# A two-layer graph network on one core: edge loads, first gathers and index load placed in earlier stages, four gathers per layer left out

**Profiler page.** One profiled execution on the slowest core, in us unless ns is written; L12 is line 12 of the kernel. 1 busy time (PEld: TensorE's weight loads), 2 busy tenths in 40 slices (PEclk: granted clock), 3 DMA queues, 4 the chain that ended last, 5 costly groups with the idle time before them and its releaser, 6 DMA issues. The chain is left out here.

```text
span 4755.0 us, 106823 instructions
## 1 busy us (share of the span) xinstructions
PE 3374.1 (71%) x20905; PEld 2956.5 (62%) x20906; DVE 3590.3 (76%) x14554; ACT 2371.6 (50%) x6569; POOL 3187.1 (67%) x3375
## 2 busy tenths in 40 slices
PE   5542566666666666666664678888888888888887
PEld 4431556655555556555553667777777777777775
DVE  8996667777777777777776678777777777777775
ACT  2210323333333333333332657777777777777775
POOL 0002777777777777777774777777777777777773
PEclk9655777777777777777777989999999999999997
DMA  3102445555555555555554444444444444444442
GB/s 112 49 26 58 143 135 145 148 147 147 148 148 148 148 148 148 147 148 146 148 148 110 115 106 112 115 115 115 115 114 115 115 115 115 115 115 114 114 114 56
DMA packets 597769, 575.24 MB, mean 121 GB/s; under 512 B 320718, under 2 KB 463060, under 8 KB 597629
## 3 DMA queue, kind: packets, MB, share of 16 engines
q0 software_dynamic: 133952, 329.07, 25.9%
q1 hardware_dynamic: 463676, 244.70, 18.9%
HBM read 536.60 MB, written 43.09 MB: 122 GB/s over the span
## 5 line engine op out<-in xcount | busy, mean ns | idle before, releaser
L1743 POOL DMA_INDIRECT crows<-c,gather_index x1664 | 1582.7, 951 | 511.1 <-issue 507.0
L1224 POOL DMA_INDIRECT bxrows<-bx,gather_index x1664 | 1575.0, 947 | 507.1 <-issue 502.2
L1260 PE MATMUL scattered<-bxrows,hotw 128*128 128x129 f32 x3328 | 670.5, 369 | 553.8 <-DVE hotw L1428 552.4
L1260 PEld LDWEIGHTS scattered<-bxrows,hotw 128*128 128x128 f32 x3328 | 585.7, 265 | 629.5 <-DVE acc L1425 462.5
L1776 PE MATMUL pre<-w1e,efT 128*128 128x129 f32 x3328 | 682.3, 288 | 158.1 <-DVE h L1984 148.8
L1425 DVE TENSOR_TENSOR acc<-acc,scattered 128x129 f32 x1664 | 466.1, 280 | 328.1 <-ACT mask L1332 321.6
L1249 PE MATMUL pre<-near,hotT 128*128 x3328 | 561.5, 338 | 214.7 <-DVE h L1402 180.1
L1249 PEld LDWEIGHTS pre<-near,hotT 128*128 128x128 f32 x3328 | 526.9, 248 | 264.1 <-issue 260.0
L1778 PE MATMUL pre<-near,hotT 128*128 x3328 | 665.2, 283 | 0.0
L1776 PEld LDWEIGHTS pre<-w1e,efT 128*128 128x128 f32 x3328 | 530.9, 201 | 184.1 <-DVE h L1984 156.4
L1428 DVE SCALAR_TENSOR_TENSOR hotw<-row_bank,places,mask 128x128 f32<-128x128 f32 x1664 | 571.8, 344 | 2.4 <-ACT mask L1332 2.2
(11 more groups left out here) (293 smaller groups left out, 5295.4 us busy)
## 6 DMA issues: line engine op xcount, KB each, us to landing
spread<-place_rows SPq DMA_DIRECT2D x416, 256.0 KB, 3.7
ef<-in_edge_attr SPq DMA_DIRECT2D x1664, 32.0 KB
bxrows<-bx,gather_index POOLq DMA_INDIRECT x1664
crows<-c,gather_index POOLq DMA_INDIRECT x1664
x_turned<-x1T SPq DMA_DIRECT2D x98, 64.0 KB
g_xT<-x_turned SPq DMA_DIRECT2D x98, 64.0 KB
x_a<-in_x SPq DMA_DIRECT2D x97, 64.0 KB
x_b<-in_x SPq DMA_DIRECT2D x97, 64.0 KB
```

Of the source, the lines that this page charges most:

```text
L1224: pool.indirect_dma_start(out=bx[q][:, k, 0:2 * D], out_offset=None, in_=s.bx[:, :], in_offset=bass.IndirectOffsetOnAxis(ap=s.index[:, g * ...
L1260: last = nc.tensor.matmul(out[:, third, at:at + W], hotw[v % 2][:, k, :], bx[v][:, k, D:D + W], start=True, stop=True)
L1743: pool.indirect_dma_start(out=crows[q][:, k, 0:D], out_offset=None, in_=s.c[:, :], in_offset=bass.IndirectOffsetOnAxis(ap=s.index[:, g * G ...
```

**Old kernel.**

| What | Before |
|---|---|
| median of 3 runs | 4762.82 us |
| the profiled execution's own time | 4756.81 us |
| its span in the trace | 4755.0 us |
| busy: TensorE / VectorE / ScalarE / GpSimd | 3374.1 / 3590.3 / 2371.6 / 3187.1 us |
| mean granted TensorE clock | 0.837 |
| layer 1's gathers (L1743), busy, mean of one, idle before them | 1582.7 us, 951 ns, 511.1 us (507.0 of it "issue") |
| chain that ended last: those gathers / issue | 33% / 11% of the span |

**Computes.**

```python
def layer0(x, edge_index, W1, b1, W2, b2, Wl, bl):
    row, col = edge_index[0], edge_index[1]
    xc, xn = x[row], x[col]
    h = relu(xc @ W1[:d] + xn @ W1[d:] + b1)
    mask = sigmoid(h @ W2 + b2)[:, 0]
    w = mask / (segment_sum(mask, row, n)[row] + 1e-09)
    agg = segment_sum(w[:, None] * xn, row, n)
    out = where((deg > 0)[:, None], 0.5 * x + 0.5 * agg, x)
    return relu(out @ Wl + bl)

def layer1(x, edge_indices, edge_features, ...):
    src, dst = edge_indices[0], edge_indices[1]
    h = concat([x[src], x[dst], edge_features], 1) @ W1 + b1
    h = relu(layernorm(h) * ln_g + ln_b)
    messages = (h @ W2 + b2) * sigmoid(edge_features @ gate_w + gate_b)
    agg = segment_sum(messages, dst, n)
    return gru(agg, x)                      # W_ih, W_hh

x = layernorm(x + layer0(x, stack([src, dst]), ...))
x = layernorm(x + layer1(x, stack([src, dst]), edge_attr_64, ...))
```

**Modification.** The loads of the edges start in the constants stage. The gathers of layer 0's first two groups are issued at the end of the schedule stage, into buffers that outlive it; layer 0 loads its first spread row first and drops some waits. The last group of each layer gathers 4 steps and not 8. Layer 1's gather indices are loaded into `gather_index` by layer 0, once all its gathers are in, and no more by layer 1. The last pairs of layer 0 use two buffers for `c`.

```diff
+NEVER = STEPS - (CHUNKS + TILES - 1)
...
 def constants_stage(nc, s, ins):
...
+        @block.sync
+        def _(sp):
+            sp.wait_ge(s.next_clear, 1)
+            for there, name in ((s.src_i, "src"), (s.dst_i, "dst")):
+                load_edges(sp, there, ins[name], 0, s.edges_in)
+            load_edges(sp, s.dst_next, ins["dst"], 1, s.next_in)
...
         @block.vector
         def _(dve):
+            dve.memset(s.src_i[:, MAIN:WIDE], LOW)
+            dve.memset(s.dst_i[:, MAIN:WIDE], 0)
+            dve.memset(s.dst_next[:, MAIN:WIDE], LOW).then_inc(s.next_clear, 1)
+            dve.memset(s.falls[:, :], 0.0)
...
 # preparation
-                sp.wait_ge(next_clear, 1)
-                for there, name in ((src_i, "src"), (dst_i, "dst")):
-                    load_edges(sp, there, ins[name], 0, edges_in)
-                load_edges(sp, dst_next, ins["dst"], 1, next_in)
...
-                dve.memset(src_i[:, MAIN:WIDE], LOW)
-                dve.memset(dst_i[:, MAIN:WIDE], 0)
-                dve.memset(dst_next[:, MAIN:WIDE], LOW)
-                dve.memset(s.falls[:, :], 0.0).then_inc(next_clear, 1)
...
+EARLY = 2
+def gathered_steps(g):
+    return G - NEVER if g == GROUPS - 1 else G
+
+def gather_rows(nc, s, there, g, done):
+    for k in range(gathered_steps(g)):
+        nc.gpsimd.indirect_dma_start(
+            out=there[:, k, 0:2 * D], out_offset=None, in_=s.bx[:, :],
+            in_offset=bass.IndirectOffsetOnAxis(ap=s.index[:, g * G + k:g * G + k + 1], axis=0),
+        ).then_inc(done, 16)
...
 # schedule, GpSimd: before and behind its own gathers
+                for q in range(EARLY):
+                    nc.gpsimd.memset(s.first_rows[q][:, :, 2 * D:2 * D + 1], 1.0).then_inc(s.ones_up, 1)
...
+                pool.wait_ge(made[0], 1)
+                for g in range(EARLY):
+                    gather_rows(nc, s, s.first_rows[g], g, s.bx_in[g])
...
 # layer 0
-        bx = [sb(f"bxrows{q}", [P, G, 2 * D + 1], F32) for q in range(R)]
+        bx = s.first_rows + [sb(f"bxrows{q}", [P, G, 2 * D + 1], F32) for q in range(EARLY, R)]
...
+        c_other = sb("c_rows_other", [P, 2, D], F32)
+        def c_of(i):
+            return c_other if isinstance(i, int) and i >= C_ALONE and (i - C_ALONE) % 2 == 0 else c
+        def c_free(i):
+            return (i if not isinstance(i, int) or i < C_ALONE else max(i - 1, C_ALONE - 1)) * 32
...
+                load_spread(0, 0)
                 sp.dma_start(tile_of[:, :], s.tile_of[0][:, :]).then_inc(steps_in, 16)
                 sp.dma_start(tile_order[:, :], s.tile_order[0][:, :]).then_inc(steps_in, 16)
-                for q in range(R):
+                for q in range(1, R):
                     load_spread(q, q)
...
                 def nodes(g, q, o):
+                    if isinstance(g, int) and g == GROUPS:
+                        for p in range(R):
+                            sp.wait_ge(rows_in[p], 16 * STEPS // R - (16 * NEVER if p == R - 1 else 0))
+                        sp.dma_start(s.index[:, :], s.index1[:, :]).then_inc(s.index_in, 16)
...
-                for g in range(GROUPS):
+                for g in range(EARLY, GROUPS):
...
             @block.tensor
             def _(pe):
-                pe.wait_ge(zeroed, R + 1)
+                pe.wait_ge(s.ones_up, R)
...
             @block.scalar
             def _(act):
-                act.wait_ge(w_in, 64)
                 act.wait_ge(steps_in, 32)
-                act.wait_ge(zeroed, R + 1)
...
-                            dve.wait_ge(c_out, j * 32)
+                            dve.wait_ge(c_out, c_free(j))
...
 # layer 1
-                sp.dma_start(s.index[:, :], s.index1[:, :]).then_inc(index_in, 16)
...
-                    for k in range(G):
+                    for k in range(gathered_steps(g)):
...
 # program: one storage for layer 0's first two and layer 1's four row buffers
+        front = sb("front_rows", [P, R * G * (D + 1)], F32)
+        rows_at = lambda q, w: front[:, q * G * w:(q + 1) * G * w].rearrange("p (k d) -> p k d", d=w)
+        s.first_rows, s.crows = [rows_at(q, 2 * D + 1) for q in range(EARLY)], [rows_at(q, D + 1) for q in range(R)]
```

More of the change, by code:

```diff
@@ L40 @@
 GROUPS = STEPS // G
+NEVER = STEPS - (CHUNKS + TILES - 1)
+assert 0 <= NEVER < G
 BODIES = GROUPS // R
@@ L424, in prepare_stage @@
         key_rows = sb("key_rows", [P, UNITS, P], F32)
-        src_i = sb("src_i", [P, WIDE], I32)
-        dst_i = sb("dst_i", [P, WIDE], I32)
+        src_i, dst_i, dst_next = s.src_i, s.dst_i, s.dst_next
         dkey = sb("dkey", [P, WIDE], I32)
-        dst_next = sb("dst_next", [P, WIDE], I32)
         padkey = sb("padkey", [P, P], I32)
@@ L439, in prepare_stage @@
             nc, s, ins, ctx, turn)
-        edges_in, w_in, x_pad = sem("edges_in"), sem("w_in"), sem("x_pad")
+        edges_in, next_in, w_in, x_pad = s.edges_in, s.next_in, sem("w_in"), sem("x_pad")
         x_in = [sem(f"x_in{i}") for i in range(4)]
@@ L445, in prepare_stage @@
         dkey_made, keys_out = sem("dkey_made"), sem("keys_out")
-        next_clear, next_in = sem("next_clear"), sem("next_in")
         xT_made, xT_evac, ab_made, ab_evac = sem("xT_made"), sem("xT_evac"), sem("ab_made"), sem("ab_evac")
@@ L1015 @@
 START = 19
+C_ALONE = -(-(GROUPS - START - 11) // R)
 FILL = 9
@@ L1048, in pair_at, with never @@
     return i
+def never(g):
+    return isinstance(g, int) and g == GROUPS
 def later(i, n):
@@ L1092, in layer0_stage @@
         spread_in = [sem(f"spread_in{q}") for q in range(R)]
-        rows_in = [sem(f"bx_in{q}") for q in range(R)]
+        rows_in = s.bx_in
         hotT_made, pre_made, pre_used, dotted = sem("hotT_made"), sem("pre_made"), sem("pre_used"), sem("dotted")
@@ L1207, in nodes @@
                         sp.sem_inc(sp_go, 1)
-                        store_rows(i, s.c, c, c_out)
+                        store_rows(i, s.c, c_of(i), c_out)
                 loop_slots(sp, steps, nodes, LAST)
@@ L1215, in _ @@
             def _(pool):
-                for q in range(R):
-                    nc.gpsimd.memset(bx[q][:, :, 2 * D:2 * D + 1], 1.0).then_inc(zeroed, 1)
-                for g in range(GROUPS):
+                for q in range(EARLY, R):
+                    nc.gpsimd.memset(bx[q][:, :, 2 * D:2 * D + 1], 1.0).then_inc(s.ones_up, 1)
+                for g in range(EARLY, GROUPS):
                     q = g % R
@@ L1222, in _ @@
                         pool.wait_ge(scattered, 3 * (g - R) + 3)
-                    for k in range(G):
[L1224 to L1227, removed]
+                    gather_rows(nc, s, bx[q], g, rows_in[q])
                 pool.wait_ge(mixed_made, PAIRS - 1)
@@ L1321, in steps @@
                         act.wait_ge(dotted, g)
+                        if not used(g, 2):
+                            act.wait_ge(w_in, 64)
                         if used(g, 3):
@@ L1389, in _ @@
                 dve.wait_ge(steps_in, 32)
-                dve.wait_ge(zeroed, R + 1)
+                dve.wait_ge(zeroed, 1)
                 def steps(g, q, o):
@@ L1395, in steps @@
                     if has(g, 1):
-                        dve.wait_ge(rows_in[v], o * (16 * G) + (0 if q == 0 else 16 * G))
+                        dve.wait_ge(rows_in[v], o * (16 * G) + (0 if q == 0 else 16 * G) - (16 * NEVER if never(g) else 0))
                         if used(g, 2):
@@ L1480, in nodes @@
                         if later(j, 1):
-                            dve.wait_ge(c_out, j * 32)
+                            dve.wait_ge(c_out, c_free(j))
                         dve.sem_inc(dve_go, 1)
-                        dve.tensor_tensor(c[:, :, :], cd_ps[:, :, 0:D],
+                        dve.tensor_tensor(c_of(j)[:, :, :], cd_ps[:, :, 0:D],
                                           bias[:, 1:2, :].to_broadcast([P, 2, D]), ALU.add).then_inc(c_made, 1)
@@ L1570, in layer1_stage @@
         spread = [sb(f"spread1_{q}", [P, G * P], BF16) for q in range(2)]
-        crows = [sb(f"crows{q}", [P, G, W], F32) for q in range(R)]
+        crows = s.crows
         ef = [sb(f"ef{q}", [P, G, DE], F32) for q in range(R)]
@@ L1610, in layer1_stage @@
         floored = sem("floored")
-        index_in = sem("index_in")
+        index_in = s.index_in
         spread_in = [sem(f"spread1_in{q}") for q in range(2)]
@@ L1973, in steps @@
                         p1 = (q - 1) % R
-                        dve.wait_ge(rows_in[p1], o * (16 * G) + (0 if q == 0 else 16 * G))
+                        dve.wait_ge(rows_in[p1], o * (16 * G) + (0 if q == 0 else 16 * G) - (16 * NEVER if never(g) else 0))
                         if used(g, 3):
@@ L2113, in program @@
         s.const_i, s.const_f = sem("const_i"), sem("const_f")
+        s.index_in = sem("index_in")
         s.keys0 = nc.dram_tensor("keys0", (STEPS, P), I32).ap()
@@ L2129, in program @@
         s.plain_rows = nc.dram_tensor("plain_rows", (1, 10 * D), F32).ap()
+        front = sb("front_rows", [P, R * G * (D + 1)], F32)
```

(11 more changed lines are left out.)

**Estimate beforehand.** The prediction took GpSimd's issue of gathers, 1.25 us each, to pace both layers. Its terms, 5 + 15 + 5.7 + 4.1 + 2 = 31.8 us, gave 4731 us, between 4722 and 4744.

**Outcome.** Change in run time: -0.57%.

The changed kernel takes 4734.05 us (median of 16 runs, 4730.84 to 4771.46) and the kernel before, on the same chip, 4763.15 us (16 runs): 29.1 us less by these medians, and by the means of all runs a ratio of 0.9943 (95% interval 0.992 to 0.9966).

The account below looks back on a forecast made before the run.

Parts of the forecast that it names:

- Gathers set the pace: Both layers: GpSimd issuing gathers paces them, 947 ns busy and about 0.30 us of issue, 1.25 us in all.
- dearer gathers: Both layers, strongest slower ending: moved buffers or transfers beside them make gathers 1% dearer, costing 41 us, ending near 4772 us.
- VectorE take over the pace: Layer 0, milder slower ending: VectorE soon sets the pace, most of the 15 us is given back, about 4744 us.
- Edge loads: Preparation: VectorE's 7.39 us wait for edges goes, but it then reaches the weights' work ahead of their loads; 5 us won.
- First gathers: Before layer 0: sixteen gathers fill GpSimd's 19.70 us idle gap; the fifth group's first gather comes near 499, not 515; 15 us.
- Four gathers fewer: Each layer's last group: VectorE gains only its wait for that group, 2.09 and 3.61 us, 5.7 together.
- Index ahead of time: Layer 1's start: loading the gather index ahead of time saves 4.10 us.
- A second buffer for c: Removes a wait of 4.55 us, most of which hides behind the matmul that makes c; 2 us counted.

**Why the prediction was right.**

I forecast 4731 us, 31.8 us less than the 4762.8 us on hand; measured are 4734.05 us, 29.1 us less. The main cause is what was named first: both layers run at the pace of GpSimd's gathers, 1.25 us each, so the time falls by as much as that stream starts earlier. The 33rd gather of layer 0, the first that needs a buffer back, comes 18.4 us earlier, and the lead is still there, to 0.1 us, at layer 0's last gather (23.4 us, with the 5.0 us of four gathers left out).

- **Gathers set the pace: right.** One costs 945 to 951 ns busy after the change and 947 to 951 ns before. The slower ending that I feared, dearer gathers, did not come, nor did VectorE take over the pace.
- **Edge loads, 5 us: too small.** I took off 2 us for a wait of VectorE for the weights, which did not come: their loads start earlier as well (VectorE reaches that work at 20.93 us, without a wait). The gain is 8.5 us where the gather index is made. With the edge loads alone put back, the points of the timeline from there on are 7.9 to 8.3 us later, and the median is 8 to 9 us longer.
- **First gathers, 15 us: too large.** I expected them to hold the barrier up by 2 us; it is 7.4 us by the kernel without them (31.3 us from the index to layer 0, and 38.7 us with them). The forecast counted 20 us for the gathers and nothing after them; they take 21.1 us, and the next stage begins 5.2 us after the last one's end. So the fifth group's first gather, which I expected near 499 us for this part alone, came at 504.5 us with the edge loads put back. With its wait of 3.65 us for the buffer, which I had seen coming, undoing the early gathers alone costs 9.3 us. This wait goes with TensorE's clock: the scatter that frees the buffer took 3.69 us at a granted clock of 0.54, and 2.19 us at 1.00 in another execution, where the wait was 2.15 us. With eight early gathers in place of sixteen the 33rd comes about as soon after the index (62.2 us, against 62.7 and 61.3 us), so half of them buy next to nothing. That the two errors nearly cancel is luck: 20 us forecast for both parts, 18.4 measured.
- **Four gathers fewer, 2.09 and 3.61 us: right.** VectorE's last group comes 2.0 us earlier than the stream's lead alone would have it in layer 0, and 3.8 us in layer 1, and not the 5 us of the gathers. With them put back in layer 1 alone the median is 3.4 us longer.
- **Index ahead of time, 4.10 us: right.** Layer 1's first gather has no wait, and the lead grows by 3.9 us there against layer 0's last c rows.
- **A second buffer for c, 2 us: half of it came.** The lead grows by 1.0 us from VectorE's last group to the last c rows. The row for the last c still names a store of c, 4.68 us after 4.55: as forecast, most of that hides behind the matmul that makes c (it ends at 2572.44 us, and the row starts at 2572.61 us). That matmul now comes later, since the copy ahead of it waits 1.89 us for a store of the transposed x1 (`x_turned`), and 1.8 to 1.9 us in four other traces with both buffers. No run took that wait away.

Added up, 18.4 + 2.0 + 1.0 + 3.9 + 3.8 = 29.1 us at VectorE's last group. The first two profiled executions differ by only 25.2 us, because the last 60 us took 61.9 us after and 58.0 us before; another execution of the changed kernel took 60.5 us there, and one with the four gathers back in layer 1 61.8 us, so most of this is TensorE's clock in that execution. That none of it is an effect of the change is not shown: the five traces without the four gathers in layer 1 have 60.5 to 63.4 us there, the three with them 58.0, 58.1 and 61.8. The medians differ by 29.1 us, and by 27.7 us in a second set of runs, which leaves a microsecond or so for it.

What holds the barrier for 5.19 us after the last early gather is not settled. The kernel before shows 4.91 us in its chain of waits from the issue of layer 1's last gather to its landing, of which 0.95 us are GpSimd's; a barrier that waits for the landing would fit, but no run took that wait away. A barrier held by a store was passed sooner: with eight early gathers SyncE's wait for its last store ends near 464.2 us and the next stage begins at 466.16 us, 2.0 us later. The Trainium skill ("Perfetto Trace Analysis", DMA Instruction — SWDGE (GPSIMD)) says that the end of such an instruction in a profile is the end of writing descriptors and not of moving the data. These rows agree: that gather's record ends after 0.95 us and its reader starts 4.9 us after its issue (4692.02 to 4696.96 us).

**What to carry to other kernels.**

Where one engine issues at an even pace, a change is worth what it does to the start of that stream and to the last thing that waits for its end; follow one numbered issue (here the 33rd gather) through the traces and the account closes. Work moved ahead of a barrier into an engine's idle time is free only until that engine, with what it must still wait for, is the last to arrive: here eight gathers were enough, and sixteen gained at most a microsecond more. And before a few microseconds in a tail are explained, profile the same kernel twice.

**What the runs showed of the hardware that was not expected.**

- A gather issued before a barrier costs more than its busy time: GpSimd's last one ends at 467.25 us, the next stage's first instruction comes at 472.43 us, and with sixteen early gathers this gap is 5.1 to 5.2 us in five traces.
- In the tail TensorE's granted clock came to 1.00 or stayed at 0.50 (the levels of 2.4 and 1.2 GHz) under nearly the same work: with the same idle stretch ahead of it (0.50 us busy in 6 us), one execution shows 1.00 and another 0.50 at 18 us past VectorE's last group. The tail was 58.0 us in the first, the kernel before the change, and 61.8 us in the second, the kernel with the whole last group in layer 1. The longest of eight tails, 63.4 us with the early gathers undone, shows 0.50 in every 4 us from 8 us past that group on.
- Matmuls can be slower where the granted clock does not show it. Between 60 and 100 us TensorE's matmuls of `w` with `xT` took 461 ns in two traces (with the early gathers undone, and with the whole last group in layer 1) and 300 to 301 ns in three others (the kernel before, and the changed one twice), at a granted clock of 0.99 to 1.00 in all five. In the first two `gather_index` is made some 36 us later; what slowed these matmuls is not known.
